# A two-layer cross-attention kernel: the channel maxima in another order, contraction rows filled to 127 and 128, and products whose result nobody reads

## The chip, the cores and the metric

The kernel runs on one core of a Trainium2 chip. A core has a matrix engine (TensorE, PE in the profile), a vector engine (VectorE, DVE), a scalar engine (ScalarE, ACT), GpSimd (POOL) and a queue for transfers (SyncE, SP). The metric is the device time of one execution in microseconds. Before the change it is 705.64 us, the median of three runs (704.35 to 706.31).

## The reference

Four batches, each 1024 positions of 320 features, with a context of 64 rows of 192. Everything is float32. The first layer is ordinary cross-attention with 20 heads of 16 features; the second has 8 heads of 40 and a second branch, here called the channel branch, in which the 192 channels of the last four context rows are queries over the whole sequence.

```python
# layer one, per batch
q = x @ Wq; k = ctx @ Wk; v = ctx @ Wv                 # 20 heads of 16
x1 = softmax(q k^T / 4) v @ Wo + bo + x
# layer two: 8 heads of 40, 60 context rows
hs = mha(x1 @ Wq, enc @ Wk, enc @ Wv)
ca_q1 = einsum('btc,th->bch', ca, Wq_ca)[:, indices]    # 192 channels, repeated to 1024
ca_hs1 = mha(ca_q1, x1, x1)                             # over the 1024 positions
ca_hs2 = mha(ca_hs1 @ Wq, ca @ Wk_ca, ca @ Wv_ca)       # over 4 tokens
out = (hs + ca_hs2) @ Wout + b_out + x1
```

Each softmax is computed with its maximum taken off.

## The kernel before

A batch of 1024 positions is worked in two halves of 512. The steps of a half of layer one are: the query projection (`project0`, three tiles of eight products), the maxima of the scores (`maxima0`, four quarters; VectorE reduces each), their transposition and spreading (`shift0`, with three DMAs), scores, exponentials, sums and values (`attend0`, parts 0 to 6), the reciprocals, the normalisation and the output projection (`output0`). Layer two has the same steps for a half (`project1`, `maxima1`, `shift1`, `scores1`, `sums1`, `values1`, `normalize1`, `output1`) and then, for the whole batch, the channel branch: `channel_maxima` (12 parts, each two products of 128 channel rows by 512 positions, each reduced by VectorE into one column), `channel_shift` (the maxima are transposed and sent by a DMA into a row of the tile `CAS`), `channel_values` (32 products of 384 columns with exponentials and values), `tokens`, `tokens_back`, `token_scores`, `token_softmax`, `spread` and `final` (the tiny attention over four tokens and its addition to the output).

Products are mostly made from float32 data split into two rounded parts; a plain float32 product appears in the profile as two records, so six instructions of such a kind show as twelve.

The order of the work is written out by hand in three lists: `START` (the first batch's first half and what prepares the weights), `STEADY`, a loop body run three times, in which the end of one batch is interleaved with the layer one of the next, and `LAST` for the end of the fourth batch. Each engine runs through the same lists and does its share of each step, so a name's place in the list is its place in all queues. Engines meet through semaphores.

Results of TensorE go into eight banks of PSUM. Banks 0 to 2 are a ring for layer one and 4 to 6 a ring for layer two: product n of a ring takes bank n mod 3 and waits until product n - 3 has been read. Bank 3 (`sums0`) and bank 7 (`sums1`) are apart; of `sums0` the first 128 columns are used. The maxima of the channels contract over 96 rows: `CAS` holds three groups of 32 rows of channel values, `GS` the matching rows of the queries' third tile, sent there by DMAs. The values contract over 97 rows, the last being the maxima against a row of ones in `GS`.

## Time and profile before

| | us |
|---|---|
| median of three runs | 705.64 |
| the profiled execution | 704.4 |
| its span, first to last instruction | 702.3 |
| mean granted TensorE clock over the span | 0.939 of full speed |

| engine | busy us | share |
|---|---|---|
| TensorE products | 630.0 | 90% |
| TensorE weight loads | 421.9 | 60% |
| VectorE | 358.9 | 51% |
| ScalarE | 293.8 | 42% |
| GpSimd | 95.4 | 14% |

Products are pipelined, so TensorE's busy time overlaps itself and does not say that it runs at its peak. Times of the rows below are counted from the span's start. The first batch's loop body runs from about 122 us, the next two follow at 282 and 442, the last batch's end from about 610. The clock column is the granted clock, 1.00 for 2.4 GHz and 0.50 for 1.2 GHz. In a row of the time order, the bracket is the idle time of the engine just before it and what released it; `128*128 128x512` is 128 contraction rows times 128 columns of weights, and a result of 128 by 512.

### The profile page before, as it was taken

Reading aid. Unit: us, or ns where it says so; the run is one execution under the profiler, and the core shown is the slowest. Engines: PE = TensorE matmul, PEld = TensorE weight load, DVE = VectorE, ACT = ScalarE, POOL = GpSimd, SP = SyncE. Lnnn points to the kernel's source line nnn. Section 1 sums busy time; section 2 is a strip of 40 time slices with the busy share of each in tenths; the row PEclk is TensorE's granted clock in tenths of the full one; section 3 lists DMA queues with packets and bytes.
Section 4 is the critical chain, followed back from the end, with each engine's and each line's share of the span. In section 5 each row is a group of like instructions: output and inputs, shape, how many; then the busy total and the mean of one; then the engine's idle time right before and its main releaser. Section 6 shows DMA issues by size and latency. Waiting matters only on the chain.

```text
span 702.3 us, 10658 instructions
## 1 busy us (share of the span) xinstructions
PE 630.0 (90%) x3670; PEld 421.9 (60%) x3670; DVE 358.9 (51%) x657; ACT 293.8 (42%) x587; POOL 95.4 (14%) x78
## 2 busy tenths in 40 slices
PE   4888979999999898999999898999999988999794
PEld 2765755675566665675557566675557656664462
DVE  4646452837752445537753435446663445466403
ACT  2234426443345454543354444533354445433161
POOL 4241500050040020050040010040031010000000
PEclk9979999999989979999889979999999979999996
DMA  8946350124101331024101341015100440000002
GB/s 257 275 114 210 96 152 1 26 64 114 33 2 39 89 117 52 22 50 128 37 1 27 87 124 58 17 40 143 37 1 12 101 125 12 1 13 1 0 1 75
DMA packets 35277, 48.38 MB, mean 69 GB/s; under 512 B 13140, under 2 KB 17668, under 8 KB 35233
## 3 DMA queue, kind: packets, MB, share of 16 engines
q1 hardware_dynamic: 33024, 41.72, 22.0%
q0 software_dynamic: 1248, 4.72, 2.3%
q10 hardware_dynamic: 960, 1.31, 0.7%
q8 instruction: 33, 0.54, 0.3%
q14 instruction: 12, 0.09, 0.0%
HBM read 17.85 MB, written 9.60 MB: 39 GB/s over the span
## 4 chain that ended last, share of the span: by engine, by line
PE 67%; DVE 14%; ACT 7%; issue 6%; DMA 3%; SPq 1%; POOL 1%; ACTq 0%; DVEq 0%; POOLq 0%
PE bank L1192 48%; PE bank L1408 6%; DVE cmax L1070 3%; PE bank L1276 3%; DVE nmax L966 3%; PE bank L1136 3%; ACT recH L745 2%; DVE nmax L1038 1%; DMA X_sb<-in_xT 1%; PE bank L1235 1%; DMA QS<-nmaxT 1%; PE bank L1323 1%; PE bank L1452 1%; PE bank L1336 1%; ACT XH L702 1%
## 5 line engine op out<-in xcount | busy, mean ns | idle before, releaser
L826 ACT ACTIVATE PO<-bank 128x384 f32<-128x384 f32 x128 | 54.1, 500 | 35.1 <-PE bank L1192 34.7
L737 ACT ACTIVATE loaded_P<-bank 128x512 f32<-128x512 f32 x80 | 43.2, 600 | 54.8 <-PE bank L1192 54.5
L1070 DVE TENSOR_REDUCE cmax<-bank 128x1 f32<-128x512 f32 x96 | 59.8, 678 | 8.3 <-PE bank L1192 8.1
L966 DVE TENSOR_REDUCE nmax<-bank 128x8 f32<-128x512 f32 x64 | 40.6, 682 | 28.7 <-PE bank L1192 28.6
L652 POOL TENSOR_TENSOR XL<-X_sb,XH 128x1024 fp32r<-128x1024 f32 x8 | 19.1, 2390 | 266.3 <-ACT XH L702 266.3
L1408 PE MATMUL bank<-PO,X1N_sb 128*64 128x192 f32 x512 | 52.0, 335 | 0.0
L1192 PE MATMUL bank<-GS_sb,CAS_sb 96*128 96x512 f32 x96 | 43.5, 499 | 6.8 <-DVE cmax L1070 3.8
L1408 PEld LDWEIGHTS bank<-PO,X1N_sb 128*64 128x64 f32 x512 | 32.6, 136 | 14.3 <-issue 9.4
L1018 DVE SCALAR_TENSOR_TENSOR X_sb<-bank,bo_sb,X_sb 128x512 f32<-128x512 f32 x24 | 18.0, 749 | 41.8 <-PE bank L1192 41.7
L1192 PE MATMUL bank<-QS,KS_sb 116*128 116x512 f32 x80 | 34.3, 513 | 4.9 <-DMA QS<-nmaxT 2.6
L1192 PE MATMUL bank<-CAS_sb,GS_sb 97*128 97x384 f32 x128 | 36.6, 375 | 2.2 <-ACT PO L826 1.8
L1030 DVE TENSOR_TENSOR q1L<-bank,q1H 128x512 fp32r<-128x512 f32 x24 | 16.6, 691 | 41.8 <-ACT q1H L778 41.8
L1192 PEld LDWEIGHTS bank<-GS_sb,CAS_sb 96*128 96x128 f32 x96 | 19.7, 207 | 29.6 <-DVE cmax L1070 11.4
L1192 PE MATMUL bank<-PO,V_sb 128*128 128x512 f32 x80 | 36.4, 601 | 0.0
L745 ACT ACTIVATE recH<-rec,group_rows 128x128 fp32r<-128x128 f32 x64 | 20.4, 391 | 37.5 <-DVE rec L1044 36.4
L709 ACT CAST q0H<-bank 128x512 fp32r<-128x512 f32 x24 | 14.1, 586 | 50.2 <-PE bank L1192 50.2
L797 ACT ACTIVATE PO<-bank 128x512 f32<-128x512 f32 x32 | 19.2, 599 | 32.4 <-PE bank L1192 32.3
L1192 PE MATMUL bank<-KB0H_sb,q0H 128*128 128x512 f32 x64 | 25.9, 474 | 6.7 <-DVE nmax L966 4.1
L1192 PEld LDWEIGHTS bank<-CAS_sb,GS_sb 97*128 97x128 f32 x128 | 22.1, 188 | 15.6 <-ACT PO L826 7.7
L778 ACT CAST q1H<-bank 128x512 fp32r<-128x512 f32 x24 | 14.1, 591 | 40.1 <-PE bank L1192 40.1
L1192 PE MATMUL bank<-q0H,Wo0H 128*128 128x512 f32 x72 | 26.2, 418 | 2.9 <-ACT q0H L759 2.9
L1192 PE MATMUL bank<-XH,Wq0H 128*128 128x512 f32 x72 | 27.0, 429 | 1.8 <-issue 1.8
(172 smaller groups left out, 1278.5 us busy)
## 6 DMA issues: line engine op xcount, KB each, us to landing
QS<-q0H SPq DMA_DIRECT2D x156, 64.0 KB, 2.0
X_sb<-in_xT POOLq DMA_DIRECT2D x6, 768.0 KB, 6.6
QS<-q0L SPq DMA_DIRECT2D x64, 64.0 KB, 2.0
out_T<-x1T SPq DMA_DIRECT2D x8, 512.0 KB, 2.9
X_sb<-in_xT SPq DMA_DIRECT2D x2, 768.0 KB, 9.2
QS<-q0H ACTq DMA_DIRECT2D x20, 64.0 KB, 6.2
QS<-nmaxT SPq DMA_DIRECT2D x8, 160.0 KB
scratch_V<-early_V SPq DMA_DIRECT2D x1, 1280.0 KB, 6.3
```

Source lines behind the costliest of these rows:

```text
L652: nc.gpsimd.tensor_tensor(XL[:], X[:, 0:2, half(s)], XH[:, 0:2].bitcast(F32), ALU.subtract)\
L737: R0.read(nc.scalar.activation(P0[:, i], R0.bank("sT", s, i)[:], ACT.Exp, scale=SCALE0), "sT", s, i)
L745: nc.scalar.activation(recH[:, c], rec[:], ACT.Copy, scale=group_rows[:, c:c + 1]).then_inc(rec_hi, 1)
L797: R1.read(nc.scalar.activation(P1[:, p], R1.bank("sT", s, p)[:], ACT.Exp, scale=SCALE1), "sT", s, p)
L826: R1.read(nc.scalar.activation(PCA[:, n % CSLOTS], R1.bank("csT", p, kt)[:, 0:PC], ACT.Exp, scale=SCALE1), "csT", p, kt)
L966: R0.read(nc.vector.tensor_reduce(nmax0[:, qt, 8 * t:8 * t + 8], R0.bank("max", s, qt, t)[:].rearrange("p (h k) -> p h k", k=NK), axis=AX. ...
L1018: R0.read(nc.vector.scalar_tensor_tensor(x, R0.bank("wo", s, t)[:], bo0[:, t:t + 1], x, ALU.add, ALU.add), "wo", s, t)
L1070: R1.read(nc.vector.tensor_reduce(cmax2[:, m, s:s + 1], R1.bank("cmax", m, s)[:], axis=AX.X, op=ALU.max), "cmax", m, s)
L1136: last = nc.tensor.matmul(bank[4 + n % 4][0:rows, 0:cols], lhsT, rhs, start=(i == 0), stop=(i == len(parts) - 1))
L1192: last = nc.tensor.matmul(ring.bank(*name)[0:rows, 0:cols], lhsT, rhs, start=(i == 0), stop=(i == len(parts) - 1))
L1276: last = nc.tensor.matmul(sums0[32 * c:32 * c + 32, 0:P], OH0[:, p], P0[:, p, P * c:P * c + P], start=(p == 0), stop=(p == PAIRS0 - 1))
L1408: last = nc.tensor.matmul(sums1[64 * i:64 * i + 64, 0:C], X1N[:, kt, head:head + 64], PCA[:, n % CSLOTS, C * i:C * i + C], start=(kt == 0) ...
```

## The change

It has three parts, with no change to what is computed.

1. In `STEADY`, the twelve `channel_maxima` parts, which stood from `maxima0` on with six of them in a row behind `output1`, start right after the second layer's own maxima. `values1` and `sums1` move behind some of layer one's maxima. `LAST` keeps its order.
2. `CAS` and `GS` get 128 rows. GpSimd sets rows 96 to 127 of `CAS` to zero once, in `context_done`, with a semaphore (`rows_clear`) for which TensorE waits in `weights_ready`; VectorE sets the same rows of `GS` to one. The channel maxima contract over 127 rows instead of 96, the values over 128 instead of 97, and the maxima's row moves from 96 to 127.
3. Two new steps of TensorE. `warm` makes 16 products of 512 columns from a zeroed tile before the first load is waited for. `hold` makes n products of 384 columns into the unused part of `sums0`. Their results are not read. Holds stand at six places in `START` (4, 3, 5, 8, 5 and 5 products), three in `STEADY` (3, 4 and 2) and three in `LAST` (3, 4 and 13).

```diff
+SHIFT1 = slice(P - 1, P)
...
-START = [("clear",), ("load_first", 0), ...
+START = [("warm",), ("clear",), ("load_first", 0), ...
-         ("context_keys",), ("maxima0", 0, 0, 2), ("maxima0", 0, 0, 3), ("shift0", 0, 0), ...
+         ("context_keys",), ("hold", 0, 4), ("maxima0", 0, 0, 2), ("hold", 0, 3), ("maxima0", 0, 0, 3), ("hold", 0, 5), ("shift0", 0, 0), ...
-         ... ("split_o0", 0, 0), ("output0", 0, 0, 0),
+         ... ("split_o0", 0, 0), ("hold", 0, 8), ("output0", 0, 0, 0),
...
-        *(("channel_values", i) for i in range(12)), ("channel_end",), ("tokens",), ("tokens_back",), ("token_scores",),
-        ("token_softmax",), ("spread",), ("final", 0), ("final", 1)]
+        *(("channel_values", i) for i in range(12)), ("channel_end",), ("tokens",), ("hold", 3), ("tokens_back",), ("hold", 4), ("token_scores",),
+        ("token_softmax",), ("hold", 13), ("spread",), ("final", 0), ("final", 1)]
...
-        GS = sb("GS_sb", [97, S], F32R)
+        GS = sb("GS_sb", [P, S], F32R)
...
-        CAS = sb("CAS_sb", [97, HC], F32R)
+        CAS = sb("CAS_sb", [P, HC], F32R)
...
-                sp.dma_start(CAS[96:97].bitcast(F32), cmaxT[:].bitcast(F32)).then_inc(cas_here, 16)
+                sp.dma_start(CAS[SHIFT1].bitcast(F32), cmaxT[:].bitcast(F32)).then_inc(cas_here, 16)
...
             def context_done():
                 pool.wait_ge(stored, STORES)
+                pool.wait_ge(weights_lo, 3)
+                nc.gpsimd.memset(CAS[96:P].bitcast(F32), 0.0).then_inc(rows_clear, 1)
+                pool.wait_ge(rows_clear, 1)
...
             def clear():
+                nc.vector.memset(recH[:].bitcast(F32), 0.0).then_inc(warm_ready, 1)
...
+            def warm():
+                pe.wait_ge(warm_ready, 1)
+                for _ in range(16):
+                    nc.tensor.matmul(sums0[:], recH[:, 0], recH[:].rearrange("p c q -> p (c q)"), start=True, stop=True)
+
+            def hold(b, n):
+
+                for _ in range(n):
+                    nc.tensor.matmul(sums0[:, P:HALF], WqH[:, 0, 0:P], WqH[:, 1], start=True, stop=True)
...
-                        products(R1, b, ("cmax", m, s), P, [(CAS[0:3 * HT, P * m:P * m + P], GS[0:3 * HT, half(s)])])
+                        products(R1, b, ("cmax", m, s), P, [(CAS[0:SHIFT1.start, P * m:P * m + P], GS[0:SHIFT1.start, half(s)])])
```

The lines of `START`, `STEADY` and `LAST` that only carry other holds are left out. In the loop body the instructions move as follows.

VectorE, in the loop body, around the first maxima of layer one for the next batch; before (`nmax0` are layer one's maxima, `cmax2` the channels', `rec1` layer two's reciprocals):

```order
L1038 TENSOR_REDUCE nmax1<-bank6 128x8
...
L957 TENSOR_TENSOR q0H<-bank2,q0H 64x512
...
L966 TENSOR_REDUCE nmax0<-bank0 128x8
L966 TENSOR_REDUCE nmax0<-bank1 128x8
L966 TENSOR_REDUCE nmax0<-bank2 128x8
...
L966 TENSOR_REDUCE nmax0<-bank0 128x8
L974 TENSOR_REDUCE nmax0<-bank1 128x2x4
L966 TENSOR_REDUCE nmax0<-bank2 128x8
...
L966 TENSOR_REDUCE nmax0<-bank0 128x8
...
L1070 TENSOR_REDUCE cmax2<-bank6 128x1
```

After:

```order
L1045 TENSOR_REDUCE nmax1<-bank6 128x8
...
L1077 TENSOR_REDUCE cmax2<-bank4 128x1
L1077 TENSOR_REDUCE cmax2<-bank5 128x1
...
L964 TENSOR_TENSOR q0H<-bank2,q0H 64x512
...
L1077 TENSOR_REDUCE cmax2<-bank4 128x1
L1077 TENSOR_REDUCE cmax2<-bank5 128x1
...
L1077 TENSOR_REDUCE cmax2<-bank5 128x1
L1077 TENSOR_REDUCE cmax2<-bank6 128x1
...
L973 TENSOR_REDUCE nmax0<-bank0 128x8
L973 TENSOR_REDUCE nmax0<-bank1 128x8
...
L1077 TENSOR_REDUCE cmax2<-bank6 128x1
...
L1077 TENSOR_REDUCE cmax2<-bank4 128x1
L973 TENSOR_REDUCE nmax0<-bank2 128x8
```

Six reductions of `cmax2` now stand ahead of the first `nmax0` and two more behind the second; before, the first came behind the seventh.

VectorE, in the loop body, from the second layer's split output (`q1L`) on; before (`x1T` is the addition of the output projection):

```order
L1056 TENSOR_TENSOR q1L<-PO1,q1H 128x512 x3
L1070 TENSOR_REDUCE cmax2<-bank6 128x1
...
L1070 TENSOR_REDUCE cmax2<-bank4 128x1
L1063 SCALAR_TENSOR_TENSOR x1T<-bank5,bo1_sb,x1T 128x512
L1063 SCALAR_TENSOR_TENSOR x1T<-bank6,bo1_sb,x1T 128x512
...
L1063 SCALAR_TENSOR_TENSOR x1T<-bank4,bo1_sb,x1T 64x512
L1070 TENSOR_REDUCE cmax2<-bank5 128x1
L1070 TENSOR_REDUCE cmax2<-bank6 128x1
...
L1070 TENSOR_REDUCE cmax2<-bank4 128x1
L1070 TENSOR_REDUCE cmax2<-bank5 128x1
L1070 TENSOR_REDUCE cmax2<-bank6 128x1
```

After:

```order
L1063 TENSOR_TENSOR q1L<-PO1,q1H 128x512 x3
...
L1077 TENSOR_REDUCE cmax2<-bank4 128x1
L1077 TENSOR_REDUCE cmax2<-bank5 128x1
L1070 SCALAR_TENSOR_TENSOR x1T<-bank6,bo1_sb,x1T 128x512
...
L1077 TENSOR_REDUCE cmax2<-bank4 128x1
L1077 TENSOR_REDUCE cmax2<-bank5 128x1
L1070 SCALAR_TENSOR_TENSOR x1T<-bank6,bo1_sb,x1T 128x512
...
L1077 TENSOR_REDUCE cmax2<-bank4 128x1
L1077 TENSOR_REDUCE cmax2<-bank5 128x1
L1070 SCALAR_TENSOR_TENSOR x1T<-bank6,bo1_sb,x1T 64x512
```

The three additions had stood side by side with all remaining reductions behind them; now two reductions stand ahead of each and eight behind the last.

TensorE, in the loop body, the token stretch; before (`CO_sb` and `hs` are the channel branch's outputs, `A_sb` the token keys):

```order
L1431 MATMUL bank<-ident_sb,CO_sb 97x128 x8
...
L1235 MATMUL bank<-ident_sb,nmax 20x128 x4
L1441 MATMUL bank<-ident_sb,hs 128x97 x2
L1441 MATMUL bank<-ident_sb,hs 64x97
...
L1441 MATMUL bank<-ident_sb,hs 128x97 x2
L1441 MATMUL bank<-ident_sb,hs 64x97
L1452 MATMUL bank<-A_sb,PO 97x32 x6
...
L1192 MATMUL bank<-QS,KS_sb 128x512
...
L1192 MATMUL bank<-QS,KS_sb 128x512 x3
...
L1192 MATMUL bank<-EX_sb,P 96x512 x2
```

After:

```order
L1449 MATMUL bank<-ident_sb,CO_sb 97x128 x8
L1158 MATMUL bank<-Wq0H 128x384 x3
...
L1253 MATMUL bank<-ident_sb,nmax 20x128 x4
L1459 MATMUL bank<-ident_sb,hs 128x97 x2
L1459 MATMUL bank<-ident_sb,hs 64x97
...
L1459 MATMUL bank<-ident_sb,hs 128x97 x2
L1459 MATMUL bank<-ident_sb,hs 64x97
L1158 MATMUL bank<-Wq0H 128x384 x4
L1470 MATMUL bank<-A_sb,PO 97x32 x6
...
L1210 MATMUL bank<-QS,KS_sb 128x512
...
L1210 MATMUL bank<-QS,KS_sb 128x512 x3
L1158 MATMUL bank<-Wq0H 128x384 x2
...
L1210 MATMUL bank<-EX_sb,P 96x512 x2
```

Three holds (`Wq0H` into the spare columns of bank 3) stand ahead of the transposition of layer one's maxima, four ahead of the token scores and two ahead of the spreading product.

## Rows read from the trace of the kernel before

**Rows 1.** The page: busy time with share and instructions; the chain by engine.

```profile
PE 630.0 (90%) x3670; PEld 421.9 (60%) x3670; DVE 358.9 (51%) x657; ACT 293.8 (42%) x587; POOL 95.4 (14%) x78
...
PE 67%; DVE 14%; ACT 7%; issue 6%; DMA 3%; SPq 1%; POOL 1%; ACTq 0%; DVEq 0%; POOLq 0%
```

**Rows 2.** Windows: us; busy time of each engine, records started; clock; DMA share, GB/s.

```profile
70.50:73.90 3.40, 3.40 (x9) 2.35 (x9) 1.21 (x2) 2.09 (x4) 2.59 (x1) 0.50 0.26 54
184.80:189.90 5.10, 4.37 (x13) 1.91 (x11) 5.10 (x10) 2.17 (x4) 0.00 (x0) 1.00 0.00 0
189.90:196.80 6.90, 6.90 (x64) 4.87 (x68) 4.82 (x9) 2.44 (x3) 2.61 (x2) 0.51 0.00 1
244.50:254.80 10.30, 9.95 (x23) 5.96 (x22) 5.51 (x14) 4.50 (x9) 2.75 (x1) 0.50 0.33 92
346.90:357.20 10.30, 10.30 (x82) 7.18 (x86) 7.28 (x13) 3.53 (x5) 3.18 (x2) 0.50 0.01 2
...
691.70:702.30 10.60, 4.60 (x8) 1.87 (x8) 4.11 (x9) 1.07 (x2) 0.00 (x0) 0.50 0.37 124
91.00:94.40 3.40, 3.14 (x8) 1.94 (x6) 1.84 (x4) 0.59 (x1) 0.00 (x0) 0.51 0.99 323
32.90:43.10 10.20, 8.64 (x35) 6.25 (x34) 6.14 (x24) 4.95 (x7) 8.51 (x4) 0.50 0.55 144
```

**Rows 3.** Time order, VectorE, first batch: start, us, instruction, idle before and releaser.

```profile
159.62 2.48 DVE L966 TENSOR_REDUCE nmax<-bank 128x8 f32<-128x512 f32 x4 [4.74 <-PE bank L1192]
...
184.81 7.25 DVE L1070 TENSOR_REDUCE cmax<-bank 128x1 f32<-128x512 f32 x12
```

**Rows 4.** Time order, TensorE, the same stretch.

```profile
154.68 0.50 PE L1192 MATMUL bank<-q1H,KB1H_sb 128*128 128x512 f32 x1 [0.70 <-ACT nmaxT L790]
...
165.99 4.56 PE L1192 MATMUL bank<-PO,V_sb 128*128 128x512 f32 x10
...
177.66 0.86 PE L1192 MATMUL bank<-q1H,W2H 128*128 128x512 f32 x3
178.36 0.86 PE L1192 MATMUL bank<-q1H,W2L 128*128 128x512 f32 x3
...
193.90 3.75 PE L1276 MATMUL bank<-loaded_P,OH_sb 128*32 128x128 f32 x80
```

**Rows 5.** Time order, TensorE, first half of the first batch.

```profile
61.02 2.39 PE L1276 MATMUL bank<-loaded_P,OH_sb 128*32 128x128 f32 x80
...
69.79 0.70 PE L1192 MATMUL bank<-q0H,Wo0H 128*128 128x512 f32 x2 [1.81 <-ACT q0H L759]
```

**Rows 6.** The chain of waits in order of time, first maxima stage.

```profile
38.41 1.89 PE bank L1235 x8
40.31 6.56 PE bank L1136 x28
```

**Rows 7.** Time order, token stretch of the first batch.

```profile
240.58 1.05 PE L1235 MATMUL bank<-ident_sb,nmax 128*20 128x128 f32 x8 [0.64 <-DVE nmax L974]
...
243.35 1.70 PE L1452 MATMUL bank<-A_sb,PO 128*97 128x32 f32 x12 [1.02 <-ACT PO L839]
```

**Rows 8.** The chain of waits, behind the token softmax.

```profile
248.84 8.73 PE bank L1192 x24
```

**Rows 9.** Time order, TensorE, end of the last batch.

```profile
692.26 1.17 PE L1192 MATMUL bank<-EX_sb,P 97*96 97x512 f32 x2 [2.38 <-DVE P L1107]
```

**Rows 10.** Time order, all engines, the program's start.

```profile
3.16 2.44 POOL L577 MEMSET X1N_sb<- 128x2808 f32 x1
...
6.83 5.49 PE L1136 MATMUL bank<-early_ctxD,early_Wk 96*128 96x256 f32 x12 [6.83 <-DMA early_Wk<-in_Wk]
...
12.52 1.47 ACT L702 CAST XH<-X_sb 128x1536 fp32r<-128x1536 f32 x1 [2.80 <-DMA X_sb<-in_xT]
...
18.11 0.79 PE L1192 MATMUL bank<-XH,Wq0L 128*128 128x512 f32 x1 [1.97 <-POOL XH L655]
...
26.48 2.75 PE L1136 MATMUL bank<-early_ctxD,early_Wk 96*128 96x256 f32 x12
```

More of the change, by code:

```diff
@@ L178, in names_of @@
             yield name
-START = [("clear",), ("load_first", 0), ("keys", 0), ("store_keys",), ("load_first", 1), ("split_query",), ("split0", 0, 0), ("load0", 0),
+START = [("warm",), ("clear",), ("load_first", 0), ("keys", 0), ("store_keys",), ("load_first", 1), ("split_query",), ("split0", 0, 0), ("load0", 0),
          ("blocks0", 0),
@@ L184 @@
          ("tables", 0), ("split_weights", 0, "Wo0"), ("maxima0", 0, 0, 0), ("split0", 0, 1), ("keys", 1), ("maxima0", 0, 0, 1),
[1 row of a table removed]
+         ("context_keys",), ("hold", 0, 4), ("maxima0", 0, 0, 2), ("hold", 0, 3), ("maxima0", 0, 0, 3), ("hold", 0, 5), ("shift0", 0, 0), ("load_first", 2), ("tokens_split",),
          ("context_queries",), ("context_values", 0), ("attend0", 0, 0, 0), ("values0_of", 1), ("attend0", 0, 0, 1),
@@ L222 @@
           ("channel_values", 0, 9), ("maxima0", 1, 1, 1), ("channel_values", 0, 10),
-          ("channel_values", 0, 11), ("maxima0", 1, 1, 2), ("channel_end", 0), ("maxima0", 1, 1, 3), ("tokens", 0), ("shift0", 1, 1),
+          ("channel_values", 0, 11), ("maxima0", 1, 1, 2), ("channel_end", 0), ("maxima0", 1, 1, 3), ("tokens", 0), ("hold", 1, 3), ("shift0", 1, 1),
           ("tokens_back", 0),
-          ("token_scores", 0), ("token_softmax", 0), ("attend0", 1, 1, 0),
-          ("spread", 0), ("final", 0, 0), ("attend0", 1, 1, 1), ("final", 0, 1), ("project1", 1, 0, 0),
+          ("hold", 0, 4), ("token_scores", 0), ("token_softmax", 0), ("attend0", 1, 1, 0),
+          ("hold", 0, 2), ("spread", 0), ("final", 0, 0), ("attend0", 1, 1, 1), ("final", 0, 1), ("project1", 1, 0, 0),
           ("project1", 1, 0, 1), ("attend0", 1, 1, 2), ("handover", 1, 0), ("load1", 1), ("attend0", 1, 1, 3),
@@ L386, in layers @@
         mask_ready, shift_ready = sem("mask_ready"), sem("shift_ready")
+        rows_clear, warm_ready = sem("rows_clear"), sem("warm_ready")
         pack0_here, pack1_here, keys1_here, blocks0_ready, blocks1_ready = (
@@ L874, in clear @@
             def clear():
+                nc.vector.memset(recH[:].bitcast(F32), 0.0).then_inc(warm_ready, 1)
                 for tile, value in ((home["ones0"][96:P], 0.0), (home["ones1"][:], 0.0), (nmaxT1[:].bitcast(F32), 0.0),
[L876 removed]
+                                    (GS[96:P].bitcast(F32), 1.0)):
                     nc.vector.memset(tile, value).then_inc(cleared, 1)
@@ L1182, in weights_ready @@
                 pe.wait_ge(here["second"], here_all["second"])
+                pe.wait_ge(rows_clear, 1)
             def products(ring, b, name, rows, parts, cols=HALF, lo=()):
@@ L1464, in final @@
                     products(R1, b, ("fin", s, t), FT[t], [(VW[:, P * t:P * t + FT[t]], P3S[:, s])])
-            run(pe, {"keys": keys, "split_query": split_query, "values0_of": values0_of, "context_keys": context_keys,
+            run(pe, {"warm": warm, "hold": hold, "keys": keys, "split_query": split_query, "values0_of": values0_of, "context_keys": context_keys,
                      "context_queries": context_queries, "context_values": context_values,
```

3 lines of the change are left out of this document (removed), and 21 rows, old and new, of tables (START, STEADY).

## The prediction

> **What bounds the kernel now.** I read the page's busy shares and its chain first [rows 1]: TensorE is busy 90% of the span and is two thirds of the chain, VectorE 14%. So a microsecond taken from VectorE counts only where TensorE waits for it, and the speed of TensorE itself counts nearly everywhere. Then the windows with the granted clock [rows 2]: the column is 1.00 (2.4 GHz) in most of the span and 0.50 (1.2 GHz) in blocks of 3.4 to 10.3 us, of which seven stand there. They repeat from batch to batch: one where the channel maxima end (189.9 and 346.9 in the first two), one behind the token softmax (244.5, and two more like it), and single ones at 32.9, 70.5, 91.0 and 691.7. Before each, TensorE waited in short pieces: 184.8 to 189.9 shows 4.37 us busy of 5.10 and VectorE busy in all of it, with matmuls of 96 rows. Last I read what TensorE waits for at those places, in the time order of both engines.
>
> In the channel-maxima stretch VectorE is the limit. Twelve reductions stand in a row at 184.81, 7.25 us, 0.604 each, while VectorE had idled 4.74 us ahead of 159.62 [rows 3], when TensorE ran the scores of layer two. The sums of layer one then start at 193.90 and take 3.75 us for 80 records [rows 4]; the same 80 take 2.39 us at full clock [rows 5].
>
> **Channel maxima spread.** Nothing is added to VectorE, 24 reductions a batch move. I walked one batch from the rows, with 0.233 us for a 512-column product at full clock (three start from 177.66, the next three from 178.36, [rows 4]) and 0.604 us for a reduction.
> - Part 0 (two products) stands ahead of a projection: +0.46 us on TensorE. Part 1 falls into the 0.70 us in which TensorE waits for ScalarE's copy (at 154.68, [rows 4]): 0. Part 2 stands among the scores: +0.46, and +0.35 because with three banks the third scores product now waits for ScalarE's exponential of the second. The scores end 1.2 us later, and VectorE's maxima of layer one start at 160.85 in place of 159.62.
> - From there VectorE has seven reductions (two of them part 3), a reciprocal (0.95) and two more before TensorE can write the last maxima bank: 160.85 + 9 x 0.604 + 0.95 = 167.2. The values of layer two, which now stand behind all four maxima, start at 167.5 in place of 165.99 [rows 4]. They take their 4.56 us; part 4 and the transposes follow, and the transposes end 0.7 us later than before. The shift, its DMA, and output1 at 177.66 therefore move to 178.3.
> - From 178.3 TensorE has 27 output products, 12 maxima products and 6 scores products: 45 x 0.233 = 10.5 us. VectorE has, beside them, three additions of 0.75 and 12 reductions, 9.5 us from 180.6. They alternate over three banks; the bank waits that I count are 1.9 us. The sums start at 178.3 + 10.5 + 1.9 = 190.7 in place of 193.9: -3.15 us.
> - If the clock then stays high, the sums take 2.39 in place of 3.75: -1.35. Together -4.5 us a batch.
> - New risk: between 161.8 and 167.5 TensorE now has about 2.4 us of work in 5.7. If the clock falls there once, 3.4 us of it lie over the values, which costs 1.7. I put that at two times in five: +0.65. Term: 3 x -3.85 = -11.6 us. Bounds: -1.5 a batch (only half of the 3.15, no clock), and -5.5 (the 10.3 us block of 346.9 goes too).
>
> **Full rows.** 127 for 96 and 128 for 97 rows. The columns streamed are the same, so by themselves 0. What they may do is the clock: from 189.9 to 196.8 and from 346.9 to 357.2 the column is 0.50 although TensorE is busy without a gap, with 96-row products at its start, whereas 3.4 us of 128-row products at 70.5 were enough for it to rise [rows 2]. I take from this that rows count. The zero rows cost one POOL memset of 1536 columns, ahead of the key blocks. POOL waits there for DMA loads anyway, and the X1N memset of 2808 columns took 2.44 us [rows 10], so about 1.3 us, hidden; uncovered, 1.3 us once.
> The Trainium skill, "TensorE: Matmul & The Clock Gate", section "What's actually happening", says that the gate goes by how busy the engine has been, and names no rows. By that rule full rows do nothing. The trace leans against it (busy 6.90 of 6.90 at 0.50), but fp32 and small products are mixed in; it is the second rival.
>
> **Unread products in waits.** 77 hold products (30 in the start, 9 a batch, 20 in the last) of 384 columns, all on TensorE. No such product stands in the trace; by its columns one takes 384/512 of 0.233 us, so 0.18 us, and 0.32 at 1.2 GHz. No row excludes that it takes as long as a 512-column one, 0.23; with that the eight below overrun their wait by 0.05. They cost nothing while shorter than the wait they stand in.
> - Eight ahead of output0, 1.45 us, in a wait of 1.81 [rows 5]. Now the clock is low from 70.5 to 73.9, with TensorE busy in all of it [rows 2], so -1.7. If it falls all the same, 0; cold, the eight are 2.6 us long: +0.8.
> - Four, three and five in the first maxima stage. Behind them the chain has 1.89 and 6.56 us [rows 6], of which about 4.7 us at 0.50: at most -2.3. Five cold ones in a wait of 1.0 us cost +0.6. I take -1.5.
> - The two fives in layer two's start: the gap before the first lies ahead of its place, so I take 0 (-1.7 to +0.9).
> - Three, four and two a batch in the token stretch. The waits there are 0.64 and 1.02 us [rows 7] and what VectorE's softmax leaves. Held, the block of 244.5 goes. Of the 8.73 us of chain [rows 8] 6.0 are at 0.50, at most -3.0. But VectorE's six additions of about 0.6 us behind them then set the pace; by my walk the projection starts at 251.6, 0.95 earlier, and its first eight products take 1.9 us for 2.9: -2.1. Held in two batches of three: 3 x -1.4 = -4.2 (0 to -6.3).
> - Last batch: thirteen, 2.34 us, in a wait of 2.38 [rows 9]. Two products on the chain get full clock; behind them VectorE's additions stay. -0.6; if cold, 4.2 us long: +1.8.
> The Trainium skill, "TensorE: Matmul & The Clock Gate", section "Part 4: PE-mode transpose", says that transposes do not count as busy for the clock in the way products do. The trace agrees: 241 to 244.5 is nearly all transposes, and the clock falls at 244.5.
>
> **Warm products.** Sixteen of 512 columns at 0.427 us (512 columns at 1.2 GHz) are 6.8 us from VectorE's memset at 1.7, so to 8.5 cold, about 7.7 if the clock rises meanwhile. The key products start at 6.83 now [rows 10]; they start 0.9 later and take the 2.75 us of their like at 26.48 in place of 5.49. But the chain goes through the load of X (ScalarE's copy at 12.52) and POOL's split, and TensorE waits for the latter until 18.11 [rows 10]. From 10.4 to 14.1 TensorE is idle in both. So 0, and 1.7 either way by when the clock rises behind 18.11, which no row tells.
>
> **Sum.** -11.6 - 1.7 - 1.5 - 4.2 - 0.6 = -19.6, on the profiled execution's 704.4 (span 702.3): 684.8. The median of the runs is 1.2 us above it, so 686.0.
>
> **Rivals.**
> 1. Clock and order both go better: the block of 346.9 and all three token blocks go, and no new one comes: 3 x -5.0 - 6.3 - 4.8 = -26, 679.5. For: the blocks are alike in every batch. Against: the thinned stretch at 162.
> 2. Full rows weigh nothing and the holds are too few. The order still gives 3 x -3.15, output0's eight -1.7, a new fall at 163 costs 0.65 a batch, the rest 0: -9 to -12, about 695. For: half of the gain hangs on a clock of which I see only the level. Against: a 96-row stretch ran gapless at 0.50.
> 3. It does not do what it says: TensorE's clock moves elsewhere in equal amounts and the bank waits take the 3.15: within 2 us, 705.6.
> 4. Slower: layer two's values, held back behind the four maxima, start cold. The fall at 163 lasts 10.3 us as at 346.9, over values, reciprocals and part of the output, 5.1 us a batch, with 1.2 + 0.7 us of delay beside it; it decides if TensorE idles in one piece there, and eats 3 x 7.0 = 21 against the 19.6: 707.
>
> **How the numbers follow.** Forecast 0.52 (its own range 682 to 691), rival 1 0.16, rival 2 0.24, rival 3 0.04, rival 4 0.04. 0.3% is 2.1 us, about what a measurement of this kernel can tell from no change. Faster 0.92, same 0.04, slower 0.04. The range 679.5 to 697 leaves some 0.1 on each side.
>
> **What would show it.** Right: the sums of layer one start 36 us behind the first scores product of layer two (39.2 now) and take 2.4 us; no row of twelve reductions; clock 1.00 from the last maxima part through the sums; the token stretch at 1.00 in most batches; mean clock 0.97 or more. Wrong: 0.50 over the values of layer two (the thinned stretch), hold products that end after the wait they stand in, or the blocks at their old places in spite of full rows. The sum fails most likely in how many blocks go, since each is worth 1.7 to 5 us.

## The result and the profile after

The changed kernel takes 686.45 us in the median of four executions (683.91 to 688.71), the kernel before beside it 705.97 (704.35 to 707.57): a ratio of 0.9742, interval 0.9687 to 0.9797. The prediction was 686.0 in a range of 679.5 to 697. The profiled execution is the slowest of the four: 688.71, span 687.0, mean clock 0.970, against 704.4, 702.3 and 0.939 [rows 1, 2]. So the two traces differ by 15.3 us of span, not 19. Ratios leave out executions more than 1.5% above the fastest of their kernel; medians in us do not.

The mean clock needs one correction. Up to the first recorded change (22.67 us in the kernel before, 7.22 here) the column counts as full, while the 512-column products there start every 0.427 us, the pace of half clock. Counted as half, the means of these two traces are 0.923 and 0.965, an estimate from their own rows.

The page of the changed kernel, busy time and chain; answers to [rows 1]:

```profile
PE 624.0 (91%) x3763; PEld 425.3 (62%) x3763; DVE 360.7 (52%) x658; ACT 294.3 (43%) x587; POOL 96.3 (14%) x79
...
PE 70%; DVE 12%; ACT 6%; issue 6%; DMA 3%; SPq 1%; POOL 1%; ACTq 0%; DVEq 0%; POOLq 0%
```

TensorE is busy 6.0 us less with 93 more instructions, and VectorE has 2 points less of the chain.

Windows of the changed kernel, columns as in [rows 2]: all its recorded stretches of half clock, called blocks below, two that the prediction speaks of (161.8 and 184.8), and at the end a long stretch at full clock that e9 is compared with:

```profile
14.00:20.80 6.80, 4.28 (x10) 3.44 (x11) 0.69 (x1) 0.58 (x1) 5.62 (x8) 0.50 1.05 378
31.10:37.90 6.80, 6.80 (x25) 6.41 (x26) 5.62 (x24) 2.98 (x4) 6.72 (x3) 0.50 0.53 151
85.70:89.10 3.40, 3.27 (x9) 2.52 (x9) 2.67 (x5) 0.00 (x0) 0.69 (x1) 0.50 0.86 215
123.30:126.70 3.40, 3.40 (x9) 2.67 (x8) 2.70 (x5) 1.74 (x3) 0.00 (x0) 0.50 0.01 2
161.80:167.50 5.70, 4.28 (x37) 2.06 (x26) 5.67 (x12) 1.28 (x4) 0.00 (x0) 1.00 0.42 105
184.80:189.80 5.00, 4.73 (x16) 2.33 (x14) 4.21 (x7) 1.93 (x4) 0.00 (x0) 1.00 0.00 0
396.30:403.10 6.80, 6.55 (x14) 4.01 (x15) 3.76 (x6) 2.51 (x5) 2.75 (x1) 0.50 0.23 81
553.40:556.80 3.40, 3.40 (x9) 1.89 (x8) 2.69 (x5) 1.28 (x3) 2.15 (x1) 0.51 0.00 0
614.80:618.20 3.40, 3.40 (x9) 2.31 (x8) 2.02 (x4) 0.60 (x1) 0.00 (x0) 0.50 0.00 0
638.70:642.10 3.40, 3.40 (x9) 2.63 (x9) 0.88 (x2) 0.00 (x0) 0.00 (x0) 0.50 0.00 0
683.10:687.00 3.90, 0.00 (x0) 0.00 (x0) 0.00 (x0) 0.00 (x0) 0.00 (x0) 0.50 0.75 242
...
254.30:343.80 89.50, 82.19 (x479) 55.14 (x478) 54.88 (x91) 37.08 (x71) 10.18 (x8) 1.00 0.22 58
```

The reader is to see three things: the blocks over the sums (189.9, 346.9) have no successor; of those behind the token softmax the first is gone, the second is shorter and the third shorter still (none, 6.8 and 3.4 us for 10.2 each); and 123.3 and 614.8 are new, while 638.7 stands where 654.1 stood before, at the same wait. The thinned stretch (161.8 to 167.5) kept its clock.

VectorE, time order, answers to [rows 3]:

```profile
159.56 1.29 DVE L973 TENSOR_REDUCE nmax<-bank 128x8 f32<-128x512 f32 x2 [1.51 <-PE bank L1210]
...
183.10 1.28 DVE L1077 TENSOR_REDUCE cmax<-bank 128x1 f32<-128x512 f32 x2
185.59 0.74 DVE L1070 SCALAR_TENSOR_TENSOR x1T<-bank,bo_sb,x1T 64x512 f32<-64x512 f32 x1 [1.21 <-PE bank L1210]
186.26 4.86 DVE L1077 TENSOR_REDUCE cmax<-bank 128x1 f32<-128x512 f32 x8
```

The row of twelve is a row of eight.

TensorE, time order. The first three rows answer to [rows 4], the next two to [rows 5], then the holds in the first maxima stage [rows 6], the token stretch [rows 7], the last batch [rows 9] and the start [rows 10]:

```profile
153.70 0.47 PE L1210 MATMUL bank<-q1H,KB1H_sb 128*128 128x512 f32 x1 [0.23 <-ACT nmaxT L796]
...
187.67 1.01 PE L1210 MATMUL bank<-GS_sb,CAS_sb 127*128 127x512 f32 x2 [0.19 <-DVE cmax L1077]
...
189.81 2.39 PE L1294 MATMUL bank<-loaded_P,OH_sb 128*32 128x128 f32 x80
...
65.57 1.58 PE L1158 MATMUL bank<-Wq0H 128*128 128x384 f32 x8
67.54 0.70 PE L1210 MATMUL bank<-q0H,Wo0H 128*128 128x512 f32 x2 [0.39 <-issue]
...
32.25 1.63 PE L1158 MATMUL bank<-Wq0H 128*128 128x384 f32 x4
...
36.77 1.57 PE L1158 MATMUL bank<-Wq0H 128*128 128x384 f32 x5
...
238.38 1.52 PE L1470 MATMUL bank<-A_sb,PO 128*97 128x32 f32 x12 [0.29 <-ACT PO L845]
...
675.10 2.53 PE L1158 MATMUL bank<-Wq0H 128*128 128x384 f32 x13
677.55 0.70 PE L1210 MATMUL bank<-EX_sb,P 97*96 97x512 f32 x2
...
1.60 6.54 PE L1153 MATMUL bank<-recH 128*128 128x512 f32 x16 [1.60 <-DVE recH L881]
7.98 2.75 PE L1143 MATMUL bank<-early_ctxD,early_Wk 96*128 96x256 f32 x12
12.35 0.69 PE L1210 MATMUL bank<-XH,Wq0H 128*128 128x512 f32 x2 [1.62 <-issue]
```

From the first scores product of layer two (153.70) to the sums of layer one (189.81) it is 36.1 us, for 39.2 before; the forecast said 36. The sums take 2.39.

To place the gain, both traces are cut at the starts of the sums of layer one (58.77 for 61.02, 113.17 for 116.21, and so on). The 15.3 us come from: start up to the first sums -2.2; second half of the first batch -0.8; the three stretches with the channel maxima -1.1, -2.9, -3.5; the three with the sums and tokens -3.0, -1.6, -2.5; the last batch +2.2.

### The profile page after: what moved, and what is told of

The parts are those of the page before. It is cut to its first block, busy times and chain, and to the rows that moved or that the text cites. A ratio compares the mean times of both kernels' runs of the same rounds, so it can differ in the third digit from the quotient of the medians.

```text
span 687.0 us, 10851 instructions
## 1 busy us (share of the span) xinstructions
PE 624.0 (91%) x3763; PEld 425.3 (62%) x3763; DVE 360.7 (52%) x658; ACT 294.3 (43%) x587; POOL 96.3 (14%) x79
## 4 chain that ended last, share of the span: by engine, by line
PE 70%; DVE 12%; ACT 6%; issue 6%; DMA 3%; SPq 1%; POOL 1%; ACTq 0%; DVEq 0%; POOLq 0%
PE bank L1210 50%; PE bank L1426 7%; PE bank L1143 3%; PE bank L1294 3%; DVE nmax L973 2%; DVE cmax L1077 2%; DVE nmax L1045 1%; DMA QS<-nmaxT 1%; ACT recH L751 1%; PE bank L1253 1%; PE bank L1341 1%; DMA X_sb<-in_xT 1%; PE bank L1158 1%; ACT PO L803 1%; PE bank L1354 1%
## 5 line engine op out<-in xcount | busy, mean ns | idle before, releaser
L1210 PE MATMUL bank<-GS_sb,CAS_sb 127*128 127x512 f32 x96 | 38.4, 455 | 5.7 <-DVE cmax L1077 2.8
L1210 PE MATMUL bank<-CAS_sb,GS_sb 128*128 128x384 f32 x128 | 36.5, 375 | 2.2 <-ACT PO L832 1.8
L1210 PE MATMUL bank<-PO,V_sb 128*128 128x512 f32 x80 | 36.1, 597 | 0.0
L1210 PE MATMUL bank<-QS,KS_sb 116*128 116x512 f32 x80 | 29.7, 447 | 6.7 <-ACT loaded_P L743 4.0
L1210 PEld LDWEIGHTS bank<-CAS_sb,GS_sb 128*128 128x128 f32 x128 | 22.0, 188 | 15.6 <-ACT PO L832 7.7
L1210 PEld LDWEIGHTS bank<-GS_sb,CAS_sb 127*128 127x128 f32 x96 | 18.1, 192 | 20.4 <-DVE cmax L1077 6.2
L649 POOL TENSOR_TENSOR CAS_sb<-TOK_sb,mCAS_sb 96x1536 fp32r<-96x1536 f32 x4 | 11.0, 2749 | 119.6 <-PE bank L1210 119.5
```

The costliest lines, as they stand in the source:

```text
L1210: last = nc.tensor.matmul(ring.bank(*name)[0:rows, 0:cols], lhsT, rhs, start=(i == 0), stop=(i == len(parts) - 1))
```

## The experiments

The times, each with the kernel before on the same chip; us is 705.6 times one minus the ratio. "Clock" is the median over the runs of the mean granted clock. In the text, theories and rivals A, B and C are those of the expectation just above the result.

| kernel | order | rows | holds | warm | ratio (interval) | gain us | clock |
|---|---|---|---|---|---|---|---|
| before again | | | | | 1.0009 (0.9971 to 1.0047) | -0.6 | 0.946 |
| e1 | x | | | | 0.9883 (0.9833 to 0.9932) | 8.3 | 0.949 |
| e2 | | x | | | 0.9952 (0.9915 to 0.9989) | 3.4 | 0.949 |
| e3 | | | x | | 0.9836 (0.9784 to 0.9888) | 11.6 | 0.971 |
| e9 | | x | x | x | 0.9824 (0.9779 to 0.9869) | 12.4 | 0.970 |
| e4 | x | | x | x | 0.9774 (0.9726 to 0.9822) | 15.9 | 0.971 |
| e5 | x | x | | x | 0.9851 (0.9807 to 0.9895) | 10.5 | 0.946 |
| e6 | x | x | x | | 0.9739 (0.9692 to 0.9787) | 18.4 | 0.979 |
| e10, changed kernel again | x | x | x | x | 0.9777 (0.9717 to 0.9836) | 15.7 | 0.970 |

**e1, the order alone.** Of the changed kernel, without warm products, holds (all places) and full rows.

```diff
-START = [("warm",), ("clear",), ...
+START = [("clear",), ...
-         ... ("hold", 0, 4), ...
-SHIFT1 = slice(P - 1, P)
+SHIFT1 = slice(96, 97)
```

> The channel maxima spread as in the changed kernel, but 96 and 97 rows, no hold and no warm products. Theory A (the order is worth 3.15 us a batch by itself, full rows keep the clock on top of it): the sums of layer one start some 35.5 us behind the first scores product of layer two (38.4 in the kernel before) and still take 3.7, since the 96-row products in front of them let the clock fall; 3 x -3.15 = -9.5, plus 0.65 a batch where the thinned stretch lets the clock fall: 696 to 698, ratio 0.986 to 0.989. Rival B (the clock goes by how busy TensorE is, rows count nothing): the closed waits alone keep the clock, the sums take 2.4, and it is 3 x -4.5 = -13.5: 692, ratio 0.981. Rival C (the order only moves waits, the gain of the changed kernel is all clock): within 2 us of 706.

Measured 0.9883. Time order of TensorE, first batch:

```profile
192.09 2.39 PE L1290 MATMUL bank<-loaded_P,OH_sb 128*32 128x128 f32 x80
```

The size is theory A's, the sums are rival B's: 96-row products lie ahead of them and all three sums of the loop body run at full clock. So the order keeps the clock there by itself, and part of its 8.3 is clock over the sums.

**e2, the full rows alone.** The lists as before.

```diff
-        GS = sb("GS_sb", [97, S], F32R)
+        GS = sb("GS_sb", [P, S], F32R)
-        CAS = sb("CAS_sb", [97, HC], F32R)
+        CAS = sb("CAS_sb", [P, HC], F32R)
```

> The old order, no hold and no warm products, but the channel maxima over 127 rows and the values over 128. Theory A (contraction rows count for the clock): the block of half clock over the sums of layer one goes or shrinks in all three batches, the sums take 2.4 in place of 3.75, and the 10.2 us block of the second batch goes: between 3 x -1.35 and 3 x -3, so 697 to 702, ratio 0.988 to 0.994. Rival B (rows count nothing): 704.5 to 707, ratio 0.998 to 1.002, the blocks stand where they stood (189.9, 346.9). A third way: the twelve reductions stay a wall, TensorE waits behind them in 0.37 us pieces, and even full rows do not carry it: the fall at 189.9 stays but is over after 3.4 us in place of 6.8: about -1 a batch, 703.

Measured 0.9952, 3.4 us. A window of this kernel and the sums:

```profile
189.90:196.50 6.60, 5.90 (x16) 2.65 (x15) 6.60 (x12) 3.08 (x5) 0.00 (x0) 1.00 0.00 1
```
```profile
196.55 2.39 PE L1294 MATMUL bank<-loaded_P,OH_sb 128*32 128x128 f32 x80
```

VectorE is busy in all 6.6 us, TensorE waits behind it as before, and the clock stays at 1.00; all three sums take 2.39. The sums are theory A's, and three times 1.35 is 4.0, about what was measured. The ratio lies just outside A's 0.988 to 0.994, and the interval takes in rival B's 0.998 and the third way's 703: this trace has lost the clock at a new place (3.4 us at 104.8) and for longer behind the first token softmax (13.7 us). So the size is weak, the sums are not.

**e3, the holds alone.** The kernel before with the holds of the changed one at the same steps.

```diff
+("split_o0", 0, 0), ("hold", 0, 8), ("output0", 0, 0, 0)
+("tokens", 0), ("hold", 1, 3), ("shift0", 1, 1)
+("hold", 0, 4), ("token_scores", 0)
+("hold", 0, 2), ("spread", 0)
 ... and so on in START and LAST
```

> The old order, 96 and 97 rows, no warm products, but all 77 holds at their places. Theory A: -1.7 ahead of output0, -1.5 in the first maxima stage, 3 x -1.4 in the token stretches, -0.6 in the last batch: -8.0, so 698, ratio 0.989; the block at 70.5 is gone, and two of the three blocks behind the token softmax. Rival B (holds only work where TensorE is already kept busy by the rest, so that they need the full rows or the new order ahead of them): the block at 70.5 goes, the token blocks stay: 703 to 704, ratio 0.997. Rival C (they overrun their waits): 706 to 710, seen as a hold that ends after the instruction that its successor waits for.

Measured 0.9836: 11.6 us for 8.0. The excess has a place. The holds stand nowhere near the sums, and yet of the three blocks over them one is left:

```profile
184.80:192.80 8.00, 7.03 (x18) 3.03 (x17) 8.00 (x14) 3.93 (x7) 0.00 (x0) 1.00 0.00 1
503.40:510.20 6.80, 6.80 (x75) 5.09 (x79) 4.26 (x8) 2.44 (x3) 3.17 (x2) 0.50 0.01 2
```
```profile
506.74 4.06 PE L1290 MATMUL bank<-loaded_P,OH_sb 128*32 128x128 f32 x80
```

The same instructions in the same order keep the clock in two batches and lose it in the third. So the program's text does not decide it alone. That the moment at which the stretch is reached decides is possible; no run here varied that by itself.

**e4, the changed kernel with 96 and 97 rows.**

```diff
-SHIFT1 = slice(P - 1, P)
+SHIFT1 = slice(96, 97)
```

> The changed kernel with the channel maxima over 96 rows and the values over 97 again; order, holds and warm products stay. Theory A (rows keep the clock over the sums and in the values): +1.35 a batch over the sums and part of the token blocks, so 690 to 694 and a mean clock near 0.955. Rival B (rows count nothing): 686.5 as the changed kernel, the sums of layer one at 2.4 us. If order and rows replace each other (closed waits alone are enough in this order), the sums stay at 2.4 and only the channel values, 97 rows in the row-poor stretch behind 225, show a new block.

Measured 0.9774, against 0.9777 for the changed kernel in its repeat and 0.9742 in its first measurement: the rows are worth nothing that can be told beside order and holds. The mean clock is 0.971, where theory A had 0.955. The sums take 2.39. One block lies over layer two's values, the new risk of the prediction, which in its trace had not shown:

```profile
165.36 6.15 PE L1206 MATMUL bank<-PO,V_sb 128*128 128x512 f32 x10
```

6.15 for 4.56 [rows 4]: 1.6 us, priced at 1.7. What the expectation called "if order and rows replace each other" is what happened over the sums; the new block that it put at the channel values did not come.

**e5, without holds; e6, without warm products; e7, the values earlier.** The last two lines are e7.

```diff
-("hold", ...)                        e5, at all places
-("warm",)                            e6
-("maxima0", 1, 0, 2), ("rec_split1", 0, 1), ("maxima0", 1, 0, 3), ("values1", 0, 1), ("channel_maxima", 0, 4),
+("maxima0", 1, 0, 2), ("values1", 0, 1), ("rec_split1", 0, 1), ("maxima0", 1, 0, 3), ("channel_maxima", 0, 4),
```

> The changed kernel without its 77 hold products; order, full rows and warm products stay. Theory A: what the holds were priced at comes back: 1.7 ahead of output0 (the block of half clock there returns), 1.5 in the first maxima stage, 4.2 in the token stretches, 0.6 in the last batch, so 686.5 + 8.0 = 694.5. Rival B (with full rows and the closed waits the clock holds by itself, the holds only pay ahead of output0 and in the first maxima stage): 689 to 690. Rival C (the holds only add work, above all in the last batch, whose span grew by 2.2 us): 684.

> The changed kernel without its 16 warm products; the rest stays. Theory A (the first keys lie off the chain that goes through the load of X): 0, within 1.7 of the changed kernel, 685 to 688. Rival B (the warm products shift the clock's later rises and falls by a part of a block in the start): up to 3 us either way, seen as blocks at other places between 14 and 45 us and nothing behind it. Rival C (warm products are worth what the keys gained, 2.7 us, since the first projection starts 1.7 earlier in the changed kernel): 688.5 to 689.5, the projection starting at 14 again.

> The changed kernel with the values of layer two moved ahead of the fourth quarter of layer one's maxima (in the changed kernel they stand behind it). Theory A (the values would otherwise wait for VectorE, which has seven reductions and a reciprocal there, and the stretch from 161 to 166 holds little TensorE work): the values start 0.5 to 0.9 us earlier, but the maxima bank behind them then reaches VectorE later: -0.3 to +0.5 a batch, 685.5 to 688. Rival B (all of the later chain is set by the transposes behind the values, so it all moves forward): 3 x -0.8 = -2.4, 684. Rival C (VectorE runs dry, and the channel maxima are late by what the values take): +1.5 a batch, 691.

e5: 0.9851, so the holds carry 7.7 us by the first measurement of the changed kernel and 5.2 by the repeat, for 8.0 priced; that is theory A. In its trace the block ahead of output0 is back (69.1). Its mean clock is 0.946; the kernel before has 0.937 beside it and 0.944 to 0.946 beside the other kernels. e6: 0.9739, theory A, the warm products are worth nothing that can be told here. Its trace is of its slowest execution (694.72, median 687.10), so the blocks in it say little of the kernel.

e7: 0.9814, 692.67 us in the median. That is the loss of theory C and more, for another reason than C gave. The values do start earlier, at 161.77, and with one block of 3.4 us in either kernel the first batch is 76.35 us from sums to sums for 76.64. But what is left behind them is now poor in TensorE work: from 166.3 to 171.8 TensorE is busy 2.62 of 5.50 us, in the changed kernel 5.50 of 5.50. The clock falls there in all three batches, at 171.8, 325.4 and 482.4. The last two:

```profile
325.40:332.20 6.80, 6.31 (x19) 4.47 (x19) 4.46 (x8) 3.00 (x6) 0.00 (x0) 0.50 0.18 39
482.40:485.80 3.40, 3.40 (x12) 2.42 (x13) 1.52 (x3) 1.06 (x2) 0.00 (x0) 0.50 0.00 0
```

**e8, rows measured by themselves.** Unread products ahead of the kernel before.

```diff
+                for rows in (64, 96, 128):
+                    for _ in range(40):
+                        nc.tensor.matmul(sums0[:], recH[0:rows, 0], recH[0:rows].rearrange("p c q -> p (c q)"), start=True, stop=True)
```

> The kernel before with 120 more products at the start, none of which is read: 40 of 512 columns each with 64, then 96, then 128 contraction rows, back to back. Columns and gaps are the same in all three. Theory A (contraction rows count for the clock): the products of 64 rows run at 1.2 GHz, 0.427 us each, for all of their 17 us; the clock rises in the 96-row run late or not at all, and surely within the 128-row run, behind which products take 0.21. Rival B (rows count nothing): the clock rises within the 64-row run, a few us after the first product, and all later ones take 0.21 us. The total is longer than the kernel before by 30 to 45 us in the one case and by 25 to 28 in the other, less what the start hides.

Windows of this kernel; the count behind TensorE's busy time is what to read. Up to the first recorded change of the clock, at 24.0, the column has no record and stands at 1.00; the pace tells it.

```profile
1.60:18.70 17.10, 17.10 (x40) 12.92 (x40) 3.88 (x12) 3.17 (x3) 7.57 (x4) 1.00 0.83 257
18.90:23.90 5.00, 5.00 (x13) 3.88 (x13) 0.00 (x0) 0.00 (x0) 0.00 (x0) 1.00 0.00 0
24.10:30.40 6.30, 6.30 (x29) 5.17 (x28) 0.00 (x0) 0.00 (x0) 0.00 (x0) 1.00 0.01 3
30.60:39.60 9.00, 9.00 (x41) 7.44 (x40) 0.00 (x0) 0.00 (x0) 0.00 (x0) 1.00 0.00 0
```

40 products of 64 rows in 17.1 us, 0.427 each, gapless: half clock to the end. With 96 rows, from 18.96, the first 11 go at the same pace, and from 24.0 they take 0.227. The 128-row run is no faster. So contraction rows do count for the clock: 64 did not raise it in 17 us, 96 did 5.0 us after their start. The warm products, the same with 128 rows from 1.6 us on, raised it sooner in all seven traces that have them: the rise is recorded between 4.5 and 7.7 us (7.2 in the changed kernel). Between 96 and 128 this shows no difference, which agrees with e4. It is one execution, and the order of the three was not varied; the warm products stand against the rival that the first 17 us are too early for any rise. All these products are of zeros.

Behind the probe this is the kernel before, some 30 us later, and only the first of its three sums in the loop body is slow: 3.46, then 2.39 and 2.39. With the old order and 96 rows 8 of 12 batches in four traces lost the clock over the sums (before, e11, e3 and this one); with the new order or full rows none of 30 in ten traces. So either of order and rows keeps the clock there, but without them its loss is no certainty.

The Trainium skill, "TensorE: Matmul & The Clock Gate", section "What's actually happening", has the gate follow how busy the engine has been. The first row here is an engine busy 17.10 of 17.10 that stays at half clock, so on this the measurement decides: busy in the records is not the whole of it.

**e9, the old order; e10 and e11, both kernels once more.**

In e9 the loop body is that of before with the three holds; e10 and e11 have no edit. The first changed line of `STEADY` in e9:

```diff
-          ("maxima1", 0, 1, 3), ("channel_maxima", 0, 0), ("project0", 1, 0, 2), ("shift1", 0, 1), ("channel_maxima", 0, 1),
+          ("maxima1", 0, 1, 3), ("project0", 1, 0, 2), ("shift1", 0, 1), ("scores1", 0, 1, 0), ("scores1", 0, 1, 1),
 ... and so on for the twelve parts
```

> The changed kernel with the loop body in its old order; full rows, holds and warm products stay. Undoing the order measures what it is worth beside the rest. Theory A (the order is worth its 3.15 us a batch, for the waits that it closes, whatever the clock does): 686.5 + 9.5 = 696, ratio 0.986 to 0.987; the sums of layer one start 38.4 behind the first scores product of layer two and take 2.4. Rival B (the holds alone gave 11.5, the order alone 8.2, and together they are near the whole, so both add): 692 to 694. Rival C (order and holds save the same clock, and the order beside holds is worth less than 1 us a batch): 688 to 689.

> The changed kernel once more, on the chip and in the call of the kernel with the old order, so that their ratio carries no difference between chips. Expected 0.972 to 0.977. For its profile: theory A (where the clock falls is set by the program): blocks of half clock again at 14, 31, 86, 123, 396, 553, 615, 639 and 683. Rival B (a stretch poor in TensorE work gives the clock an occasion, and chance decides in each execution whether it is taken): the blocks of the start and the end again, those between 120 and 600 at other places or in other number.

> The kernel before once more, as a control: ratio 1.000 within 0.4%. For its profile: theory A (the program sets the places): half clock over the sums of layer one in all three batches, 3.75 us each, and 10.2 us blocks behind the three token softmaxes. Rival B (chance in each execution): the blocks behind the token softmax stay, since the stretch ahead of them is poorest in TensorE work, but the sums take 2.4 in one or two of the batches. Under B part of the 1.35 a batch that the prediction gave to the order and the full rows was the luck of one profile.

e9 is 691.15 us in the median, e10 689.17; the ratios differ by 0.0047, 3.3 us, with intervals that overlap. That lies between rival B and rival C. The traces are sharper. TensorE in e9, the start of the sums in the second batch's second half and in the third batch's first:

```profile
257.61 2.39 PE L1294 MATMUL bank<-loaded_P,OH_sb 128*32 128x128 f32 x80
...
348.86 2.39 PE L1294 MATMUL bank<-loaded_P,OH_sb 128*32 128x128 f32 x80
```
```profile
258.00:348.80 90.80, 83.64 (x473) 54.79 (x461) 54.77 (x91) 37.45 (x71) 9.80 (x8) 1.00 0.22 57
```

91.25 us at full clock in the old order. In the changed kernel the same runs from 254.28 to 343.80, at full clock too (its window above): 89.52. At equal clock the order is worth 1.73 us a batch, not 3.15. The other two batches agree: 91.28 for 89.55, and 78.43 for 76.64 with one block of 3.4 us in either.

e11 had rival B wrong and theory A right: the repeat of the kernel before has its blocks over the sums at 191.0, 351.4 and 515.3 and behind the softmaxes at 245.6, 406.0 and 566.5. Its windows and sums in the loop's first two passes:

```profile
191.00:197.90 6.90, 6.90 (x53) 4.58 (x57) 5.50 (x10) 3.00 (x5) 2.02 (x1) 0.51 0.00 1
245.60:255.90 10.30, 9.94 (x24) 6.05 (x25) 5.51 (x14) 4.50 (x9) 2.75 (x1) 0.50 0.29 84
351.40:358.20 6.80, 6.80 (x75) 5.02 (x79) 4.25 (x8) 2.44 (x3) 3.21 (x2) 0.50 0.01 2
```
```profile
195.68 3.41 PE L1276 MATMUL bank<-loaded_P,OH_sb 128*32 128x128 f32 x80
...
354.70 4.09 PE L1276 MATMUL bank<-loaded_P,OH_sb 128*32 128x128 f32 x80
```

So what the prediction read off one trace came again in a second, though not in e8, and the untraced runs of the kernel before beside it spread from 694.2 to 708.7. e10 is mixed: its blocks of the start are where the changed kernel's first trace has them, to 0.1 us, behind the softmaxes none is left, and one lies over layer two's values (474.51, 6.15 us). Against the trace of e11 it is 17.5 us shorter.

**e12, more holds.** Six, seven, three, two, nine and eight more, ahead of the waits in front of the remaining blocks.

```diff
+("hold", 0, 6), ("maxima0", 0, 1, 1)      +("hold", 0, 7), ("normalize1", 0, 0)      in START
+("hold", 1, 3), ("maxima0", 1, 0, 3)      ("spread", 0), +("hold", 0, 2)             in STEADY
+("hold", 9), ("channel_maxima", 0)        +("hold", 8), ("channel_maxima", 10)       in LAST
```

> The changed kernel with 45 more holds, in the waits ahead of which its trace shows a block of half clock: six ahead of layer one's second maxima quarter in the start (a wait of 1.77 at 85.4), seven ahead of layer two's first normalisation (1.43 at 121.6), three ahead of layer one's fourth maxima quarter and two behind the token spreading in each batch (0.91 at 165.3 and 0.45), nine and eight in the last batch (1.74 at 612.5, 1.84 at 637.8). Theory A (a wait closed by unread products keeps the clock, each block is worth 1.7 us): the blocks at 86, 123, 615 and 639 go, -6.8, and -1 to -2 in the loop body: 678 to 680, mean clock 0.985. Rival B (the clock then falls in the next poor stretch instead): 685 to 687. Rival C (holds that overrun delay the maxima, which VectorE waits for): 688 to 690.

Measured 0.9786 (0.9741 to 0.9832), 689.0: rival C's time. The blocks of 86, 123, 615 and 639 are gone, as theory A said, and the mean clock is 0.979 for 0.970 (A had 0.985), but the ratio is that of e10 (0.9777). The two traces, e12's and the changed kernel's, both span 687.0 us. Where the blocks went, e12 is shorter: 2.6 us from the first sums to the third, 1.7 behind the second token softmax and 1.9 in the last batch. It lost as much elsewhere, nearly all in the loop body. At the loop's second and third pass TensorE stood still with nothing to wait for that the profile shows, in stretches that became 2.1 and 1.5 us longer:

```profile
293.25 0.73 PE L1210 MATMUL bank<-X1L,W1H 128*128 128x512 f32 x2 [1.74 <-issue]
448.77 0.73 PE L1210 MATMUL bank<-X1L,W1H 128*128 128x512 f32 x2 [1.23 <-issue]
```

And behind the first and third token softmax it has blocks of 3.4 and 6.8 us (242.0 and 552.6), where the changed kernel's trace had none and 3.4: 1.0 and 1.1 us longer. So rival B, the clock falling in another poor stretch, holds for a part. No version here beats the changed kernel beyond the intervals; e6 equals it.

## Why the prediction was right

**The place and the signs.** VectorE's row of reductions set when the sums start, and spreading it moved them by what the walk said: 36.1 for 36. No row of twelve is left, the holds fit their waits (eight in 1.58 for 1.45, with output0 starting 6.38 behind the end of the sums, as before [rows 5]), the warm products gave nothing (e6). Rival 4 did not come: no batch of any kernel with the new order had 10 us of half clock over the values. Rival 3 is out by the time itself and by e1.

**What was luck.** The forecast of 686.0 was met more closely than its terms. On the trace from which they were read the change gives 15.3 us of span, not 19.6, and 1.75 of these are an earlier load of X. The first measurement's ratio gives 18.2 us, the repeat's 15.7. The holds and the last batch fell short; the order's stretches, with their sums, gave 11.9 for 11.6, though not as the prediction divided it.

**The term that was mis-sized: the order's -3.15 us a batch.** At equal clock it is -1.73. Of the 39.22 us of before, 0.76 were half clock already, since the block of 189.9 begins 4.0 us ahead of the sums; e9, in the old order and at full clock, takes 38.46, from 152.32 to 190.78. The walk counted that as a closed wait. The rest, 0.66, is about what part 0 costs ahead of the first scores product: from the sums before (at 254.28, and 257.61 in e9) to that product the changed kernel is 0.57 longer.

**What made up for it: the clock over the same stretch.** Half clock from 189.9 on cost 0.76 before the sums and 1.36 in them. In their traces order alone (e1), rows alone (e2) and rows with holds (e9) have none of the three such blocks, holds alone one of three. So they do not add: the single gains are 8.3, 3.4 and 11.6, sum 23.3, and the whole is 15.7 to 18.2. Who credits each part with what it does alone counts this block up to three times. The prediction counted it once, for the order, which helped its sum to hold, and gave the rows a credit of their own only in words; e4 gives them none.

**Full rows.** "I take from this that rows count" was right as a statement on the chip (e8) and needed only half of the step: 96 rows raise the clock too. Rival 2 (rows weigh nothing and holds too few) failed in its second half, not its first.

**The new risk.** Priced at 2 in 5 and 1.7 us. In the seven traces with this order (e7 aside) the values lost the clock in 6 of 21 batches: 1.6 us each in e4 and e10, 1.0 in the four of e5 and e6.

**Output0's holds.** -1.7 forecast. The block of 70.5 is gone, and output0 gains 1.3 on its way, from -2.25 us at its start against before to -3.54 behind it. Up to the next sums 0.5 of it is lost again, in a stretch where a block stands at 85.7 in place of 90.9.

**First maxima stage.** -1.5 forecast, about -0.5 found: the holds themselves ran at half clock, four in 1.63 and five in 1.57, and the block of 32.9 only became 6.8 long from 10.2. The other 1.75 of the start's 2.2 is the load of X: ScalarE's copy starts at 10.77 for 12.52 [rows 10], and the first projection at 12.35 for 14.09. That cannot be put down to the change: the copy starts between 10.35 and 12.53 in the traces with warm products, between 10.79 and 12.82 in those without (e8 left out).

**Token stretch.** -4.2 forecast. Off the 3.0, 1.6 and 2.5 above come 1.36, 1.65 and 1.49 for the sums themselves: -1.6, +0.1 and -1.05, together -2.6. This trace held the clock in one of the three; e10, which held it in all, has -1.6 each. So a held stretch is worth 1.6, not 2.1, and two of three held lies between the two traces. The prediction also read "nearly all transposes" into 241 to 244.5. TensorE's rows there are transposes to 242.3, 1.3 us, then 1.02 idle, then token scores from 243.35 [rows 7]; so the fall at 244.5 does not tell transposes from the wait. No term hangs on it.

**Last batch.** -0.6 forecast, +2.2 found, and no case of the prediction had it. The thirteen holds did what they should, but beside the old block of 654.1, now at 638.7, there is a new one at 614.8; e12, which has neither, is 1.9 us shorter there. And the channel maxima start later. TensorE, changed kernel, then e9, then before:

```profile
612.53 0.73 PE L1210 MATMUL bank<-GS_sb,CAS_sb 127*128 127x512 f32 x2 [1.74 <-DMA GS_sb<-q1H]
```
```profile
616.80 0.73 PE L1210 MATMUL bank<-GS_sb,CAS_sb 127*128 127x512 f32 x2 [0.66 <-DMA GS_sb<-q1H]
```
```profile
628.95 0.73 PE L1192 MATMUL bank<-GS_sb,CAS_sb 96*128 96x512 f32 x2 [0.67 <-DMA GS_sb<-q1H]
```

The transfer is issued at the same distance from the work ahead of it and lands 1.1 us later, 3.07 after its issue for 1.98 in e9 and 2.00 before. Up to there the three run the same `LAST`. Why is open.

**The clock as a whole.** Without holds the mean clock is 0.937 to 0.949 whatever else is changed (before, e1, e2, e5), with them 0.970 to 0.979 (e3, e4, e6, e9, e10, e12; 0.974 in the changed kernel's first measurement), and 0.962 in e7. With the unrecorded start counted as half the traces still divide so, less widely: at most 0.943 without holds, at least 0.946 with them. The holds make the clock, the order makes fewer waits, and this is what the runs show best. The prediction split the gain 11.6 to the order and 8.0 to the holds. What each adds to the rest is 3.3 to 5.8 for the order (e9 against the repeat and the first measurement; three times 1.73 is 5.2) and 5.2 to 7.7 for the holds (e5). What is left of the whole is the block over the sums, which order or rows fetch alike.

**Rival 1's bound.** Its 4.8 for the terms outside the batches has no rows behind it: they add to 3.8 (1.7, 1.5 and 0.6), so its time would be 680.5. Nothing else changes.
